# A cross-attention and feed-forward kernel on one core: the low-rank product as two float32r matmuls, and the first group's fills in another order

## The chip, the core and the metric

The kernel runs on one core of a Trainium2 chip. A time is the device time of one execution, in microseconds, as the slowest core sees it; here there is only one core. The engines are PE (TensorE: matmuls, and the transpositions that it does as matmuls against a unit matrix), DVE (VectorE), ACT (ScalarE), POOL (GpSimd) and SP (SyncE, which only issues DMAs here). Three separate executions were timed, and one more was run under the profiler.

## What is computed

All data is float32. `x` and `ctx` are 32 sequences of 64 tokens and 512 channels.

```python
def xattn(q, k, v, ...):
    y = x @ W.T + bias                        # each of q, k, v
    y = y + 0.1 * amp[0] * einsum('bhsdi,hij->bhsdj', y, interference)
    scores = einsum('bhqdm,bhkdm->bhqkm', qh, kh) / sqrt(dk)
    weights = softmax(scores, axis=3)
    out = einsum('bhqkm,bhkdm->bhqdm', weights, vh)
    return out @ Wo.T + bo

def ffn(h, W, b, A, B, gate_w, gate_b):
    out = h @ W.T + b
    selected = top_1(softmax(h @ gate_w.T + gate_b))      # one of the ranks 8, 16, 32, 64
    lora = (h @ A[:r].T) @ B[:, :r].T                     # r: the selected rank of the token
    return out + lora

x = x + xattn(layernorm(x), ctx, ctx)
x = x + ffn(layernorm(x))
```

There are 16 heads, 4 channels `m` and `dk` = 8.

## The kernel before

**Groups and units.** The 2048 tokens are cut into eight groups of four sequences (256 tokens, two tiles `j` of 128). A group's attention is done in eight units `u`: four sequences times two halves of the heads. `iteration(it)` on each engine walks through the units of one group, and the groups are handled as `ZERO` (group 0), six like ones (`usual`), `FINAL` (group 7) and `AFTER` (what is left of group 7). The instructions of all engines are written out by hand, each engine has its own program (`block.sync`, `gpsimd`, `scalar`, `vector`, `tensor`), and they meet at semaphores.

**Fills.** All the large products and transpositions that feed or follow the attention are called fills: named pieces of work that PE puts into one of the two PSUM banks of `fill`. `c0`, `c1` are the transpositions of the two tiles of `ctx`; `x0`, `x1` those of the normed `x` (`xn`); `q0`, `q1`, `k0` to `k3`, `v0`, `v1` the projections; `o0`, `o1` the output projection; `h0`, `h1` the transpositions of the second layer norm; `xa` the product with A and the gate weights; `xt` the transposition of the routed `xam`; `f0` to `f3` the feed-forward product with the low-rank product added. `W...` are transpositions of the weights of `o` and `f`. The tables `SLOTS`, `ZERO_SLOTS` and `LAST_SLOTS` say in which unit a fill is done, once before the exponentials' product (first row) and once behind it (second row). The order of names alone gives each fill its bank (even or odd place), the count of `fill_done` at which it is ready (`done`), and the count of `bank_drained` from which its bank is free (`free`) and at which it is emptied (`drained`). So PE, ACT and DVE walk through the same names: PE fills, ACT or DVE empties, and two fills later the bank is used again.

**Precision by parts.** A float32 product is made of three float32r products: high by high, low by high and high by low part (`three`, L977). ACT writes the high part of a fill (a copy to float32r), DVE the low part (`lo_part`, L685: the bank minus the high part), and `hi_made` counts the high parts that DVE waits for (`SPLIT`, `split`).

**The low-rank product.** `route` (L746 to L762) picks the rank and writes `xam`, two tiles of 64 columns, zero above the rank that was picked. PE transposes both tiles at once (`xt`, L1051), ACT copies the result to `xaT` (L521): rows 0 to 63 hold the first tile, 64 to 127 the second. `bT` holds B transposed, twice, one copy on each half of the rows. `out_lora` (L988) adds the product of 64 rows to the bank of `f`, in float32:

```python
def out_lora(j, bank):
    rows, cols = slice(j // 2 * NR, (j // 2 + 1) * NR), slice(j % 2 * (DM // 2), (j % 2 + 1) * (DM // 2))
    return mm(bank[:, 0:DM // 2], xaT[rows, :], bT[rows, cols], start=False, stop=True)
```

**The start.** ACT issues the loads of the five weights. SP issues those of the interference matrix, the biases (`bcol`, L355), A, the gate weights and B (L357 to L360), then `x` and `c` of group 0 and the biases that are needed as rows. PE first mixes the interference into the weights of k, q and v, twelve banks (L947), which go out as high and low parts. Then come four fills of weights, numbered by hand (`weight_bank`, `weight`): A and the gate weights transposed (agT, L954), B (bT, L958), the biases of q and k (bqk, L964) and that of v (bv, L968). DVE does a part of the permutation of `Wo` (`permute_wo`, L338) ahead of the low parts of v, then the layer norm of group 0. Then all engines do the fills of `BEFORE`, the `PREP` names: `c0`, `c1`, `x0`, `x1`, `k0` to `k3`, `q0`, `q1`. POOL does its half of `permute_wo`, clears `v_blk`, adds `bo` to `x`, and rounds the first keys and queries (`round_k` L417, `round_q` L422); PE's first scores (L1101) wait for that, DVE's masks (L720, L722) for the last evacuation.

**Inside a unit.** PE makes the scores (L1101), DVE their maxima (`top`, L878), PE transposes those (`turn`, L1117), DVE makes the shifts (`shift`, L887, L891), PE adds shifts and scores (`pick`, L1135, then L1138), ACT takes the exponentials (`prob`, L583), PE multiplies with the values in the next unit (L1079, L1086), and DVE divides (L824, L826). The layer norms are on DVE, with a square root by Newton steps (L618 to L629); POOL rounds keys and queries of the next sequence meanwhile.

Of the kernel before, what the change touches and what calls it, by code (L numbers as in the profile page):

```python
# [27 lines left out]
F32R = mybir.dt.float32r  # L28
# [5 lines left out]
P = 128  # L34
# [7 lines left out]
def xattn_ffn(nc, x, ctx, wq, bq, wk, bk, wv, bv, inter, amp, wo, bo, wf, bf, la, lb, gw, gb, out):  # L42
# [19 lines left out]
    WEIGHT_FILLS = 4  # L62

# [21 lines left out]
    SPLIT = ("c0", "c1", "x0", "x1", "h0", "h1", "H0") + LATE  # L85
    WEIGHT_SPLITS = 3 * KC
    STEP, STEP_SPLITS = len(ORDER), 6
    FIRST = WEIGHT_FILLS + len(PREP)
    SECOND = FIRST + len(OWN + PREP + LATE)
    assert WEIGHT_FILLS % 2 == 0  # L90
# [6 lines left out]
    class Iteration:  # L97
# [22 lines left out]
        def split(self, name):  # L120

            if self is BEFORE:
                before = WEIGHT_SPLITS
            elif isinstance(self.g, int) and self.g == 0:
                before = WEIGHT_SPLITS + 4
            elif self is AFTER:
                before = WEIGHT_SPLITS + 8 + len(LATE) + (NG - 2) * STEP_SPLITS + 3
            else:
                before = (self.g - 1) * STEP_SPLITS + (WEIGHT_SPLITS + 8 + len(LATE))
            return before + ([n for n in self.names if n in SPLIT].index(name) + 1)  # L130

# [10 lines left out]
    BEFORE = Iteration(-1, 1, True, False, WEIGHT_FILLS, ((PREP,), ((),)))  # L142
# [24 lines left out]
    with ExitStack() as stack:  # L167
# [38 lines left out]
        bT = sb("bT", [TT * NR, DM])  # L206
# [39 lines left out]
        xam = sb("xam", [P, TT, NR])  # L246
        xaT = sb("xaT", [TT * NR, P])
# [41 lines left out]

        weight_done = sem("weight_done")  # L290
# [54 lines left out]
        def _(sp):  # L345
# [53 lines left out]
        def _(pool):  # L399
# [36 lines left out]
            pool.wait_ge(mask_made, 3)  # L436
            for fills, step in ((QK[2:], round_k), (QK[:2], round_q)):
                for bank, count in BEFORE.last_drained(fills):
                    pool.wait_ge(bank_drained[bank], count)
                step(0, 0)  # L440

# [16 lines left out]

# [726 lines left out]
```

## Time and profile before

| | us |
|---|---|
| median of three executions | 588.72 (588.4 to 590.27) |
| the profiled execution | 590.97, of which the span is 589.2 |
| mean granted TensorE clock | 0.959 of 2.4 GHz |
| PE busy | 515.5 (87%) |
| DVE busy | 438.5 (74%) |
| ACT busy | 230.3 (39%) |
| POOL busy | 141.4 (24%) |
| first `top` of the first unit | 56.33 |
| from one like group to the next (`top` of the last unit, on the chain, at 304.41 and 368.11) | 63.7 |

The span goes from the first to the last instruction of the profile. Busy times overlap, so they don't add up; which engine sets the time in a stage is read from the waits there. The chain that ended last is followed back from the last instruction, at each step to what released it; by engine PE has 62% of the span on it, DVE 25%, ACT 6%, DMAs 3%.

### The profile page before, as it was taken

The page shows a single profiled execution, that of the slowest core. Times are in us where ns is not written, and L with a number is a line of the kernel's source. Part 1 is how long each engine was busy: PE and PEld are TensorE (multiplying, and loading weights), DVE is VectorE, ACT ScalarE, POOL GpSimd, SP SyncE. Part 2 cuts the span into 40 slices and gives each one's busy share as a digit, 9 for nine tenths or more (in the row PEclk, how much of TensorE's full clock was granted, in tenths as well). Part 3 has the DMA queues.
Part 4 walks back from the last instruction along what each step waited for, and adds up shares of the span by engine and source line. Part 5 has one row for each costly group of instructions (what it writes and reads, how often), then busy time and mean ns, then how long its engine had stood idle before and what let it go on. Part 6 is the DMA issues. An engine that isn't in the chain of part 4 may idle for free.

```text
span 589.2 us, 16061 instructions
## 1 busy us (share of the span) xinstructions
PE 515.5 (87%) x7010; PEld 442.9 (75%) x7010; DVE 438.5 (74%) x1068; ACT 230.3 (39%) x478; POOL 141.4 (24%) x115
## 2 busy tenths in 40 slices
PE   3767978899998999899989999999989999868856
PEld 3756767777887798778877788779877888757746
DVE  4853675888877787878987797778777886687752
ACT  2512245445532454335613553246332563433210
POOL 0414310307030421115030703042110603050010
PEclk9959898999999999999999999999989999998997
DMA  6920002002000100102000200110010000000000
GB/s 209 283 72 1 2 1 73 2 2 72 2 3 37 44 31 3 38 1 73 1 3 37 73 3 2 38 54 21 3 37 1 2 2 27 13 1 2 2 37 36
DMA packets 12637, 19.78 MB, mean 34 GB/s; under 512 B 3540, under 2 KB 3540, under 8 KB 12568
## 3 DMA queue, kind: packets, MB, share of 16 engines
q1 hardware_dynamic: 9928, 13.52, 7.1%
q10 hardware_dynamic: 2640, 5.24, 2.7%
q8 instruction: 55, 0.90, 0.7%
q14 instruction: 14, 0.11, 0.1%
HBM read 14.57 MB, written 4.19 MB: 32 GB/s over the span
## 4 chain that ended last, share of the span: by engine, by line
PE 62%; DVE 25%; ACT 6%; DMA 3%; issue 2%; POOL 0%; SPq 0%; ACTq 0%; DVEq 0%; POOLq 0%
PE fill L977 37%; PE s_exp L1138 7%; PE o_ps L1079 4%; PE o_ps L1086 3%; DVE top L878 3%; PE s_exp L1135 3%; DVE v_blk L734 3%; DVE half_vr L625 3%; ACT prob L583 2%; DVE rden L824 2%; DMA hT_xbo<-in_L_xattn_Wo_dram 2%; PE turn L1117 2%; PE fill L988 2%; DVE half_vr L627 2%; DVE st L606 2%
## 5 line engine op out<-in xcount | busy, mean ns | idle before, releaser
L583 ACT ACTIVATE prob<-s_exp 128x1024 f32<-128x1024 f32 x64 | 65.8, 1029 | 197.0 <-PE s_exp L1138 197.0
L417 POOL TENSOR_TENSOR k_top<-qk,chan_mask 128x1024 fp32r<-128x1024 f32 x32 | 61.1, 1909 | 205.8 <-ACT qk L500 166.0
L878 DVE TENSOR_REDUCE top<-s_max 128x16 f32<-128x1024 f32 x64 | 77.8, 1216 | 15.8 <-PE s_max L1101 15.4
L1138 PE MATMUL s_exp<-qk_masked 64*128 64x128 f32 x1024 | 73.6, 280 | 0.0
L455 POOL TENSOR_TENSOR x_y<-x_y,bf_row 128x512 f32<-128x512 f32 x16 | 20.1, 1281 | 199.5 <-DVE x_y L794 199.5
L1138 PEld LDWEIGHTS s_exp<-qk_masked 64*128 64x128 f32 x1024 | 64.2, 189 | 0.0
L824 DVE RECIPROCAL rden<-o_ps 128x128 f32<-128x128 f32 x64 | 61.2, 957 | 3.7 <-PE o_ps L1086 1.7
L500 ACT ACTIVATE qk<-fill,bqk 128x256 f32<-128x256 f32 x64 | 28.5, 471 | 70.1 <-PE fill L977 70.1
L554 ACT ACTIVATE qk_masked<-qk,chan_mask 128x256 f32<-128x256 f32 x124 | 55.6, 500 | 0.0
L1079 PE MATMUL o_ps<-prob,ones 128*32 128x128 f32 x1024 | 41.7, 281 | 5.1 <-ACT prob L583 3.8
L977 PE MATMUL fill<-cT_hi,wT_k_hi 128*128 128x256 f32 x128 | 40.1, 313 | 1.9 <-DVE cT_lo L685 1.9
L1086 PE MATMUL o_ps<-prob,v_blk 128*32 128x64 f32 x2048 | 40.8, 221 | 0.0
L891 DVE SCALAR_TENSOR_TENSOR shift<-turn,shift 8x128 bf16<-8x128 f32 x128 | 36.6, 286 | 3.1
L1079 PEld LDWEIGHTS o_ps<-prob,ones 128*32 128x32 f32 x1024 | 24.4, 110 | 19.0 <-issue 9.6
L977 PE MATMUL fill<-actT_hi,wT_q_hi 128*128 128x256 f32 x128 | 37.4, 292 | 0.9 <-DVE actT_lo L685 0.9
L734 DVE TENSOR_TENSOR v_blk<-fill,bv_row 64x256 f32<-64x256 f32 x64 | 27.0, 422 | 14.3 <-PE fill L977 13.7
L977 PE MATMUL fill<-cT_lo,wT_k_hi 128*128 128x256 f32 x128 | 37.5, 293 | 0.0
L977 PE MATMUL fill<-cT_hi,wT_k_lo 128*128 128x256 f32 x128 | 37.5, 293 | 0.0
L1086 PEld LDWEIGHTS o_ps<-prob,v_blk 128*32 128x32 f32 x2048 | 37.3, 111 | 0.0
L887 DVE TENSOR_SCALAR shift<-turn 128x128 bf16<-128x128 f32 x64 | 18.4, 288 | 24.9 <-PE turn L1117 24.4
L977 PE MATMUL fill<-actT_lo,wT_q_hi 128*128 128x256 f32 x128 | 36.0, 281 | 0.0
L977 PE MATMUL fill<-actT_hi,wT_q_lo 128*128 128x256 f32 x128 | 35.9, 280 | 0.0
(173 smaller groups left out, 1281.5 us busy)
## 6 DMA issues: line engine op xcount, KB each, us to landing
x_in<-in_x_dram SPq DMA_DIRECT2D x8, 512.0 KB, 4.1
c_in<-in_ctx_dram SPq DMA_DIRECT2D x8, 512.0 KB, 3.6
out_dram<-x_y SPq DMA_DIRECT2D x7, 512.0 KB, 2.8
qk<-in_L_xattn_Wk_dram ACTq DMA_DIRECT2D x1, 1024.0 KB, 5.5
qk_masked<-in_L_xattn_Wq_dram ACTq DMA_DIRECT2D x1, 1024.0 KB, 6.3
v_blk<-in_L_xattn_Wv_dram ACTq DMA_DIRECT2D x1, 1024.0 KB, 9.0
hT_xbo<-in_L_xattn_Wo_dram ACTq DMA_DIRECT2D x1, 1024.0 KB, 12.9
x_y<-in_L_ffn_W_dram ACTq DMA_DIRECT2D x1, 1024.0 KB, 15.6
```

The lines of the kernel that those rows point to most:

```text
L417: nc.gpsimd.tensor_tensor(k_top[b % 2][:], k_sb[par][:, :, toks].unsqueeze(2).broadcast_to([P, KC, M, S]), chan_mask[:].unsqueeze(1).unsqu ...
L500: last = nc.scalar.activation(dst[:, kb, :], bank[:, kbl * GT:(kbl + 1) * GT], ACT.Identity, bias=bqk[:, w, kb:kb + 1])
L554: return nc.scalar.activation(k_chan[b % 2][:, :, part], k_sb[par][:, :, toks], ACT.Copy, scale=chan_mask[:, part:part + 1])
L583: nc.scalar.activation(prob[:].rearrange("p a b c n -> p (a b c n)"), s_exp[:].rearrange("p a b c n -> p (a b c n)"), ACT.Exp, scale=SCALE)\
L734: last = nc.vector.tensor_tensor(dst[:, 0:3:2, :, m2 * DK:(m2 + 1) * DK], bank[rows, cols].rearrange("p (w h d) -> p w h d", w=2, d=DK), b ...
L824: nc.vector.reciprocal(rden[:], o_den.rearrange("p (a s) -> p a s", a=2)).then_inc(rden_done, 1)
L878: nc.vector.tensor_reduce(top[:, :, 0:2 * M], s_max[:].rearrange("p r k m s -> p r (k m) s"), AX.X, ALU.max)\
L891: last = nc.vector.scalar_tensor_tensor(shift[r0 + 32:r0 + 32 + 2 * M, :], turn[r0:r0 + 2 * M, 0:P], -1.0, shift[r0:r0 + 2 * M, :], ALU.mu ...
L977: last = mm(dst, a(i_), b(j_), start=(c == 0 and n_ == 0), stop=(c == KC - 1 and n_ == 2 and not more))
L1079: mm(o_den[strip, :], ones[:, window], prob[:, r, kbl, mp, :], start=(mp == 0), stop=(mp == 1), skip_group_check=True, tile_position=(0, s ...
L1086: last = mm(o_num[strip, a * S:(a + 1) * S], v_blk[:, b, h, window], prob[:, r, kbl, mp, a * S:(a + 1) * S], start=False, stop=(mp == 1), ...
L1138: last = mm(s_exp[:, r, kbl, mp, :], k_chan[b % 2][rows, kb, 2 * mp:2 * mp + 2].rearrange("p m s -> p (m s)"), q_par[b % 2][rows, kb].rear ...
```

## The change

Line numbers in the rows are those of the kernel before; in the changed kernel L947 is L969, L964 is L1007, L1015 is L1032, L977 is L976, L685 is L697, L878 is L905, and L988 stays.

**The low-rank product.** `xam` becomes four tiles of 64 columns: each token's 64 values twice, side by side. Its place is now the first quarter of `hT`, which is free by then. PE transposes 128 columns at a time, so there are two transpositions, and the bank holds, for each token tile, the values twice on 128 rows. ACT writes the high part of that (`xaT[0]`), DVE the low part (`xaT[1]`). B's two copies become one high part and one low part on the two halves of the rows (`b_parts`, float32r). `out_lora` is then two float32r matmuls of 128 rows, one with the high and one with the low part of `xaT`; their sum holds all four products of parts.

**The start.** The weight fills get names and stand in one list with the others, and the weights of k, q and v stand ahead of `bq`, `k0` and `ag`. The loads of `c` and `x` go from SP's queue to ACT's, behind the weights of k and of q; SP's loads of A, gate weights and B wait for `c`, and its rows of biases for `x`. DVE's layer norm comes behind `c1`, its part of `permute_wo` at the end. POOL rounds the first keys first, and clears `v_blk` behind the first queries.

```diff
-    WEIGHT_FILLS = 4
+    FIRST_NAMES = ("bq", "c0", "c1", "k0", "k1", "k2", "k3", "x0", "x1", "ag", "bv", "q0", "bt", "q1")
...
-    SPLIT = ("c0", "c1", "x0", "x1", "h0", "h1", "H0") + LATE
+    SPLIT = ("c0", "c1", "x0", "x1", "h0", "h1", "H0", "xt", "bt") + LATE
...
-        bT = sb("bT", [TT * NR, DM])
+        b_parts = sb("b_parts", [2 * NR, DM], F32R)
...
-        xam = sb("xam", [P, TT, NR])
-        xaT = sb("xaT", [TT * NR, P])
+        xam = hT_xbo[:, 0, 0:TT * 2 * NR].rearrange("p (j w r) -> p j w r", j=TT, w=2)
+        xaT = [sb(f"xaT_{part}", [2 * NR, TT, P], F32R)[:] for part in ("hi", "lo")]
...
+            sp.wait_ge(c_loaded, 16)
             sp.dma_start(ag_raw[0:NR, :], la).then_inc(ag_loaded, 16)
...
-            sp.wait_ge(w_loaded["q"], 16)
-            sp.dma_start(x_sb[:], x_t[0]).then_inc(x_loaded, 16)
-            sp.wait_ge(w_loaded["v"], 16)
-            sp.dma_start(c_sb[:], c_t[0]).then_inc(c_loaded, 16)
+            sp.wait_ge(x_loaded, 16)
...
-            permute_wo(pool, nc.gpsimd, 1).then_inc(wo_permuted, 1)
-            pool.wait_ge(weight_done, 3 * KC)
-            nc.gpsimd.memset(v_blk[:], 0.0).then_inc(tiles_zeroed, 1)
-            pool.wait_ge(row_loaded, 16 * 3)
-            pool.wait_ge(x_loaded, 16)
-            make_xbo(0, 0)
...
+            before_rounds(QK[2:], round_k)
+            pool.wait_ge(row_loaded, 16 * 3)
+            make_xbo(0, 0)
+            permute_wo(pool, nc.gpsimd, 1).then_inc(wo_permuted, 1)
+            before_rounds(QK[:2], round_q)
+            pool.wait_ge(weight_done, 3 * KC)
+            nc.gpsimd.memset(v_blk[:], 0.0).then_inc(tiles_zeroed, 1)
...
                     act.wait_ge(inter_loaded, 16 * (HB + 1))
+                    act.dma_start(c_sb[:], c_t[0]).then_inc(c_loaded, 16)
+                elif n == "v":
+                    act.dma_start(x_sb[:], x_t[0]).then_inc(x_loaded, 16)
...
-                    evac(it, name, lambda bank: nc.scalar.activation(xaT[:], bank[:, 0:P], ACT.Copy))
+                    act.wait_ge(fill_done, it.done(name))
+                    nc.scalar.activation(xaT[0], fill[:, it.bank(name), 0:TT * P].rearrange("p (j t) -> p j t", j=TT),
+                                         ACT.Copy).then_inc(hi_made, 1)
...
+                    if name == "bt":
+                        lo_part(b_parts[NR:], fill[NR:, bank, :], b_parts[NR:]).then_inc(bank_drained[bank], 1)
+                        return
+                    if name == "xt":
+                        lo_part(xaT[1], fill[:, bank, 0:TT * P].rearrange("p (j t) -> p j t", j=TT), xaT[0])\
+                            .then_inc(bank_drained[bank], 1)
+                        return
...
+            weight_los(0, "k")
+            do_fill(BEFORE, "c0")
+            do_fill(BEFORE, "c1")
+            dve.wait_ge(x_loaded, 16)
+            layer_norm(0, 0, x_sb, xn)
+            weight_los(1, "q")
+            do_fill(BEFORE, "x0")
+            do_fill(BEFORE, "x1")
+            do_fill(BEFORE, "bv")
+            weight_los(2, "v")
+            do_fill(BEFORE, "bt")
+            permute_wo(dve, nc.vector, 0).then_inc(wo_permuted, 1)
...
-                rows, cols = slice(j // 2 * NR, (j // 2 + 1) * NR), slice(j % 2 * (DM // 2), (j % 2 + 1) * (DM // 2))
-                return mm(bank[:, 0:DM // 2], xaT[rows, :], bT[rows, cols], start=False, stop=True)
+                cols = slice(j % 2 * (DM // 2), (j % 2 + 1) * (DM // 2))
+                for part in range(2):
+                    last = mm(bank[:, 0:DM // 2], xaT[part][:, j // 2, :], b_parts[:, cols], start=False, stop=(part == 1))
+                return last
...
+                if name == "bq":
+                    pe.wait_ge(bias_loaded, 16 * 3)
...
-                    last = tr(bank[:, 0:P], xam[:].rearrange("p j r -> p (j r)"), ident[:])
+                    for i in range(TT):
+                        last = tr(bank[:, i * P:(i + 1) * P], xam[:, i].rearrange("p w r -> p (w r)"), ident[:])
...
+            weights(0, "k")
             for name in BEFORE.names:
+                if name == "k0":
+                    weights(1, "q")
+                elif name == "ag":
+                    weights(2, "v")
                 do_fill(BEFORE, name)
```

On PE, at the start of the program, this stood before (the banks `s_max` and `s_exp` take the mixed weights of k, q and v, whose raw forms lie in `qk`, `qk_masked` and `v_blk`; `prob` holds A and B, `bcol` the biases):

```order
L947 MATMUL s_max<-qk 128x128 x8
L947 MATMUL s_exp<-qk 128x128 x8
L947 MATMUL s_max<-qk,qk_masked 128x128 x8
L947 MATMUL s_exp<-qk,qk_masked 128x128 x8
L947 MATMUL s_max<-qk,v_blk 128x128 x8
L947 MATMUL s_exp<-qk,v_blk 128x128 x8
L954 MATMUL fill<-ident,prob 128x68 x4
L958 MATMUL fill<-ident,prob 128x128 x4
L964 MATMUL fill<-bcol,qk 128x2 x4
L968 MATMUL fill<-qk,bcol 128x128 x4
L1015 MATMUL fill<-ident,c_in 128x128 x8
L1019 MATMUL fill<-ident,xn 128x128 x8
```

And this stands there now, up to the first products of the keys:

```order
L969 MATMUL s_max<-qk 128x128 x8
L969 MATMUL s_exp<-qk 128x128 x8
L1007 MATMUL fill<-bcol,qk 128x2 x4
L1032 MATMUL fill<-ident,c_in 128x128 x8
L969 MATMUL s_max<-qk,qk_masked 128x128 x8
L969 MATMUL s_exp<-qk,qk_masked 128x128 x8
L976 MATMUL fill<-cT_hi,wT_k_hi 128x256
```

The biases of q and k and the transpositions of `c` have moved ahead of the weights of q; A, B and the weights of v have moved behind the keys.

On DVE, in unit 6 of a like group, this stood before, from the last instruction of the routing on:

```order
L762 TENSOR_TENSOR xam<-xa,more 128x2x32
L878 TENSOR_REDUCE top<-s_max 128x2x8 [waits scores_done]
L685 TENSOR_TENSOR oT_lo<-o_sb,oT_hi 128x2x64 [waits o_hi]
L887 TENSOR_SCALAR shift<-turn 128x128 [waits max_turned]
L891 SCALAR_TENSOR_TENSOR shift<-turn,shift 8x128 [waits shift_hi]
```

And this stands there now (`xam` is told by the name of the tile that it lies in, `hT_xbo`):

```order
L758 TENSOR_TENSOR hT_xbo<-xa,more 128x4x32
L905 TENSOR_REDUCE top<-s_max 128x2x8 [waits scores_done]
L697 TENSOR_TENSOR oT_lo<-o_sb,oT_hi 128x2x64 [waits o_hi]
L697 TENSOR_TENSOR xaT_lo<-fill,xaT_hi 128x256 [waits hi_made]
L914 TENSOR_SCALAR shift<-turn 128x128 [waits max_turned]
L918 SCALAR_TENSOR_TENSOR shift<-turn,shift 8x128 [waits shift_hi]
```

The routing is twice as wide, and the low part of `xt` has come in ahead of the shift, with a wait for ACT's high part.

## Rows read from the trace of the kernel before

**Rows 1.** Windows: busy time of each engine, then granted clock, DMA share, GB/s.
```profile
57.00:64.00 7.00, 6.50 (x23) 4.35 (x23) 4.33 (x11) 1.00 (x2) 4.50 (x4) 0.52 0.00 0
```

**Rows 2.** Timeline of the start, PE and SP: start, length, instruction, idle time before.
```profile
7.28 0.51 SPq L355 DMA_DIRECT2D bcol<-in_L_xattn_bv_dram  x1
9.43 3.71 PE L947 MATMUL s_max<-qk 128*128 128x128 f32 x16 [2.27 <-DVE qk L673]
12.97 1.95 PE L947 MATMUL s_exp<-qk 128*128 128x128 f32 x16
29.72 1.06 PE L1015 MATMUL fill<-ident,c_in 128*128 128x128 f32 x4
55.79 0.50 PE L1101 MATMUL s_max<-k_top,q_top 64*128 64x256 f32 x4 [3.15 <-POOL q_top L422]
```

**Rows 3.** DMA issues of the first 40 us: KB, us to landing.
```profile
bcol<-in_L_xattn_bq_dram SPq DMA_DIRECT2D x1, 2.0 KB, 3.1
bcol<-in_L_xattn_bk_dram SPq DMA_DIRECT2D x1, 2.0 KB, 8.6
bcol<-in_L_xattn_bv_dram SPq DMA_DIRECT2D x1, 2.0 KB, 11.8
```

**Rows 4.** Start: ACT and DVE in the timeline, and the instructions of line L338.
```profile
22.62 0.67 ACT L535 ACTIVATE wT_v_hi<-s_exp 128x256 fp32r<-128x256 f32 x1
25.25 2.02 DVE L685 TENSOR_TENSOR wT_v_lo<-s_exp,wT_v_hi 128x256 fp32r<-128x256 f32 x4
25.83 0.40 ACT L526 ACTIVATE agT<-fill 128x272 f32<-128x272 f32 x1 [2.55 <-PE fill L954]
52.67 0.84 ACT L500 ACTIVATE qk<-fill,bqk 128x256 f32<-128x256 f32 x2 [2.00 <-PE fill L977]
53.61 1.22 DVE L720 TENSOR_TENSOR qk_masked<-qk,chan_mask 128x1024 f32<-128x1024 f32 x1 [13.10 <-ACT qk L500]
56.33 1.22 DVE L878 TENSOR_REDUCE top<-s_max 128x16 f32<-128x1024 f32 x1
...
L338 DVE COPY qk<-hT_xbo x8: 272/488/505, 20.3 to 23.0; 128x128 f32<-128x128 f32 x8
```

**Rows 5.** The chain that ended last, in a middle group: start, length, what.
```profile
354.13 0.33 PE s_exp L1135 x8
355.65 1.62 PE fill L977 x12
357.26 0.11 PE fill L1051
360.06 0.63 PE fill L988 x2
...
369.63 1.41 PE fill L977 x12
371.03 0.17 PE fill L988
373.07 2.99 PE fill L977 x12
```

**Rows 6.** Timeline of the same group: DVE, POOL and PE around unit 7.
```profile
362.96 0.42 DVE L769 TENSOR_TENSOR x_y<-fill,x_y 128x256 f32<-128x256 f32 x1 [1.71 <-PE fill L988]
364.42 1.89 POOL L417 TENSOR_TENSOR k_top<-qk,chan_mask 128x1024 fp32r<-128x1024 f32 x1 [3.21 <-PE s_max L1101]
364.48 1.84 DVE L625 TENSOR_TENSOR half_vr<-rstd 128x2 f32<-128x2 f32 x1
369.30 0.33 PE L1117 MATMUL turn<-ident,top 128*128 128x128 f32 x1 [1.73 <-DVE top L878]
```

**Rows 7.** Timeline, DVE and POOL at unit 6; then the chain, a later group.
```profile
356.05 0.41 DVE L762 TENSOR_TENSOR xam<-xa,more 128x16 f32<-128x16 f32 x3
358.31 1.90 POOL L417 TENSOR_TENSOR k_top<-qk,chan_mask 128x1024 fp32r<-128x1024 f32 x1 [20.70 <-ACT qk L500]
...
433.48 2.56 PE fill L977 x12
```

More of the change, by code:

```diff
@@ L428, in round_qk, with before_rounds @@
                 round_q(b, par)
-            permute_wo(pool, nc.gpsimd, 1).then_inc(wo_permuted, 1)
-            pool.wait_ge(weight_done, 3 * KC)
-            nc.gpsimd.memset(v_blk[:], 0.0).then_inc(tiles_zeroed, 1)
-            pool.wait_ge(row_loaded, 16 * 3)
-            pool.wait_ge(x_loaded, 16)
-            make_xbo(0, 0)
-            pool.wait_ge(mask_made, 3)
-            for fills, step in ((QK[2:], round_k), (QK[:2], round_q)):
+            def before_rounds(fills, step):
                 for bank, count in BEFORE.last_drained(fills):
@@ L700, in _ @@
                     last.then_inc(weight_drained, 1)
-            dve.wait_ge(x_loaded, 16)
-            layer_norm(0, 0, x_sb, xn)
-            dve.wait_ge(tiles_zeroed, 4)
-            for m2 in range(2):
-                windows = ones[m2 * S:(m2 + 1) * S, :].rearrange("p (w c) -> p w c", w=3)
-                nc.vector.memset(windows[:, 0:3:2, m2 * DK:(m2 + 1) * DK], 1.0).then_inc(ones_made, 1)
-            n = WEIGHT_FILLS - 1
-            dve.wait_ge(fill_done, n + 1)
-            dst, src = v_order(bv_row[:], fill[:, n % 2, :])
-            nc.vector.tensor_copy(dst[0], src[0])
-            nc.vector.tensor_copy(dst[1], src[1]).then_inc(bank_drained[n % 2], 1)
-            dve.wait_ge(bank_drained[n % 2], n // 2 + 1)
-            dve.wait_ge(row_loaded, 16 * 3)
-            dve.wait_ge(ones_made, 2)
             def mask_qk(b, par):
@@ L786, in do_fill @@
                 dve.wait_ge(fill_done, it.done(name))
-                if name[0] == "v":
+                if name == "bv":
+                    dst, src = v_order(bv_row[:], fill[:, bank, :])
+                    nc.vector.tensor_copy(dst[0], src[0])
+                    nc.vector.tensor_copy(dst[1], src[1]).then_inc(bank_drained[bank], 1)
+                elif name[0] == "v":
+                    if it is ZERO and j == 0:
+                        dve.wait_ge(tiles_zeroed, 4)
                     v_evac(j)(fill[:, bank, :]).then_inc(bank_drained[bank], 1)
@@ L805, in do_fill @@
                     add_out(j, fill[:, bank, :]).then_inc(bank_drained[bank], 1)
-            for name in BEFORE.names:
-                do_fill(BEFORE, name)
+            for m2 in range(2):
+                windows = ones[m2 * S:(m2 + 1) * S, :].rearrange("p (w c) -> p w c", w=3)
+                nc.vector.memset(windows[:, 0:3:2, m2 * DK:(m2 + 1) * DK], 1.0).then_inc(ones_made, 1)
+            weight_los(0, "k")
[10 more added lines that the diff above has]
+            permute_wo(dve, nc.vector, 0).then_inc(wo_permuted, 1)
+            dve.wait_ge(bank_drained[BEFORE.bank("bv")], BEFORE.drained("bv"))
+            dve.wait_ge(row_loaded, 16 * 3)
+            dve.wait_ge(ones_made, 2)
             for bank, count in BEFORE.last_drained(QK):
@@ L925, in _ @@
             pe.wait_ge(ident_made, 1)
-            def weight_bank(n):
-                if n >= 2:
-                    pe.wait_ge(bank_drained[n % 2], n // 2)
-                return fill[:, n % 2, :]
             pe.wait_ge(spread_made, 1)
@@ L938, in _, with weights @@
             pe.wait_ge(mix_made, KC)
-            for w, name in enumerate("kqv"):
+            def weights(w, name):
                 pe.wait_ge(w_loaded[name], 16)
@@ L1000, in needs @@
                         pe.wait_ge(bank_drained[it.bank(n_)], it.drained(n_))
-                if name[0] == "W":
+                if name == "bq":
+                    pe.wait_ge(bias_loaded, 16 * 3)
+                    for kb in range(KC):
+                        last = mm(bank[:, 2 * kb:2 * kb + 2], mix[:, kb, :], bcol[:, 0:2, kb], start=True, stop=True)
+                elif name == "bv":
+                    for kb in range(KC):
+                        last = mm(bank[:, kb * P:(kb + 1) * P], bcol[:, 2, kb:kb + 1].broadcast_to([P, P]), mix[:, kb, :],
+                                  start=True, stop=True)
+                elif name == "ag":
+                    pe.wait_ge(ag_loaded, 16 * (2 + TT))
+                    for c in range(KC):
+                        last = tr(bank[:, c * NA:(c + 1) * NA], ag_raw[:, c * P:(c + 1) * P], ident[0:NA, 0:NA])
+                elif name == "bt":
+                    for c in range(KC):
+                        last = tr(bank[:, c * P:(c + 1) * P], b_raw[:, c].rearrange("p j r -> p (j r)"), ident[:])
+                elif name[0] == "W":
                     if name == "Wo0":
```

95 lines of the change are left out of this document (44 added, 51 removed).

## The prediction

> **What bounds the kernel now.** I read the windows first (busy time and granted clock by stretch), then the timeline of the first 57 us, then the chain that ended last in a middle group, then the waits around it. The kernel has a start of some 56 us, in which weights, biases, `c` and `x` become the first queries and keys, and then eight groups that PE and DVE hand to each other, six of them alike and 63.7 us long. The start is where time lies idle: DVE's first `top` stands at 56.33 [rows 4]. From 57 to 64 the granted clock was 0.52, so mostly the lower of its two levels, 1.2 GHz [rows 1], after PE had waited 3.15 for the first rounded queries, to 55.79 [rows 2]. In a middle group the reader is to see in [rows 5] that the chain runs on PE through `f0` and `f1`, over to DVE, and back to PE for `f3` and the next group's `o0`; `f2` is not on it, because PE then waits 1.73 us for DVE's `top` [rows 6].
>
> **The low-rank product (out_lora, L988), in each of six like groups.** Before, it is one float32 matmul on 64 rows, run as two passes: 0.63 us between the products of `f0` and of `f1` [rows 5]. After, it is two float32r matmuls of the shape of L977, of which twelve take 1.41 us [rows 5], so 2 x 0.118 = 0.235.
> - `f0`: 0.63 - 0.235 = 0.40 saved, on the chain.
> - `f1` and `f3`: there the old passes share the array with the `pick` and score matmuls that follow. From the last product of `f3` to the next group's first matmul it is 373.07 - 371.03 = 2.04; the same way without a low-rank product is 355.65 - 354.13 = 1.52 [rows 5]. So the old one costs 0.52 there, and 0.52 - 0.235 = 0.28 is saved at each.
> - `f2`: 0.40 saved on PE, but it turns into a longer wait for `top` (1.73 becomes some 2.1): nothing.
> - `xt`: a second transposition, the first takes 0.11 of the chain [rows 5]; I take 0.13, lost on the chain.
> - DVE's new low part of `xt` (128x256, one operand in PSUM; as L769 of that shape 0.42, [rows 6]) stands ahead of `shift` in unit 6 and waits for ACT's copy, which is twice as wide. It holds `shift` up by some 0.4. Its cover: PE has `f0` and `f1` to do before it wants `shift`, and DVE itself waits 1.71 for `f1` [rows 6]. Of these 1.71, 0.67 go to the earlier `f1` and 0.4 to the delay; if the cover were gone, the 0.4 would be on the chain. The routing's instructions on `xam` get twice as wide: three take 0.41 now [rows 7], so between nothing and 0.4 more, I take 0.15. They end at 356.46, and PE reads them at 357.26 [rows 5, 7]: nothing.
>
> Behind `f1` stands DVE's Newton step, and it is pinned by POOL: L625, a tiny piece (three larger ones of the routing take 0.41 together, [rows 7]), took 1.84 from 364.48, while POOL's `k_top` ran from 364.42 for 1.89 [rows 6]. `k_top` starts when PE has done the scores behind `f1`, so it moves by what they move: 0.40 + 0.28 - 0.13 = 0.55. With `f3` a group gains 0.55 + 0.28 = **0.83**, six groups **5.0**. Bounds: 0.55 (nothing at `f3`) and 1.2 (all three at 0.40 and no transposition), so 3.3 to 7.2.
>
> The Trainium skill, "TensorEngine Tiling (Array Packing)", section "Key Properties", lets matmuls on different row tiles run in parallel; taken at its word, the old 64-row product would hide the whole 0.33 of `pick` at `f1` and `f3`, would cost 0.30 and not 0.52, and the six groups would gain 2.6 less. The row shows 2.04 against 1.52, and the sum goes by it.
>
> **The last groups.** The last iteration handles the seventh group's products with other slots; its bounds are 0 and one group's 0.83, I take 0.2, since there ACT's copy of `xt` comes behind its masks. At the very end nothing covers the new steps: transposition 0.13, wider copy 0.2 (256 columns take ACT 0.42, [rows 4], against 128), the low part 0.42, less 0.40 for the first product: **0.4 lost**.
>
> **The start.** The fills are now in the order bq, c0, c1, k0 to k3, x0, x1, ag, bv, q0, bt, q1, with the weights of k, q and v ahead of bq, k0 and ag. So PE does keys while `x` is normed, and waits for A and B (in place at 25 us, [rows 4]) only when it has other work behind it. But bq is first, and it waits for all three bias loads. The third is issued at 7.28 and lands 11.8 later, at 19.1; the first landed in 3.1, alone on the rings, the second in 8.6 [rows 2, 3]. The loads of `c`, `q` and `x` that now fill ACT's ring meanwhile are as large as those before, so I take 19.1; its bounds are 10.4 (7.28 + 3.1) and some 20.
> - The weights of k end where they end now, 12.97 + 1.95 = 14.9 [rows 2]. PE waits 4.2 for the biases. As its clock fell soon after the wait of 3.15 [rows 1, 2], I take it to fall here too, and to be back some 5.5 us later, a little less than the 6.7 it took there (7 us at 0.52).
> - From 19.1, at the lower clock: bq, eight passes as a bank of weights has, at most 1.85, with 2 columns instead of 128, taken as 1.5; c0 and c1 1.06 each; first bank of q 3.71 / 2 = 1.85, then at the full clock three at 1.95 / 2 less their overlap, 0.9 each [rows 2]: 27.3. k0 to k3 4 x 1.41: 32.95. x0, x1 0.55 each (half of 1.06): 34.05. Four banks of v: 37.65. ACT's two activations of 0.67 behind the last bank, about 1.2, and agT 0.40 [rows 4]: 39.25, where q0 may start. q0 2.82, ACT's evacuation 0.84 [rows 4], q1 2.82, evacuation 0.84: 46.6. The same evacuation ended at 53.5 [rows 4].
> - DVE beside it: the layer norm and the low parts of q lie under k0 to k3. From bv (PE done at 39.0) eleven pieces of 0.5 [rows 4] lead to 44.6, then the permutation of `Wo`, eight copies of 0.272 to 0.488 [rows 4]: 46.8 to 48.5, I take 47.7. So DVE, not q1, is last by a little. The masks start at 47.7 against 53.61 and lead to `top` in 1.8 to 2.7 (L720 1.22 and half of it, or 56.33 - 53.61, [rows 4]): about 49.7. **6.6 gained.** POOL's permutation and clearing of `v_blk` move off the path.
> - In the first unit PE waits 2.0 for the queries and 1.5 for `top`, about as long together as the one wait before, so I let the clock fall as it did from 57 to 64 [rows 1]: nothing.
>
> **The sum.** -6.6 - 5.0 - 0.2 + 0.4 = -11.4. The profiled execution took 590.97 us, with a span of 589.2, so it would be 579.6; it stands 2.25 above the median of the three runs, 588.72, of which 1.4 is one fall of the clock (below). Against the median the forecast is **577.3 us**.
>
> **Rivals.**
> - *The biases land by 14.9.* PE then neither waits 4.2 nor runs 5.5 us at the lower clock (2.7 lost): 6.9 more, **570.4**. For it: the first load took only 3.1. Against: the second, 8.6. In the Trainium skill, "DMA: Bandwidth & Descriptors", section "Queues, rings and completion order", an engine empties a whole packet of a ring before it turns to the next, so a load of tiny elements would pass in a few turns; that is this rival, and the 11.8 of the third load [rows 3] speaks against it. Chance 0.15.
> - *The clock stays up in the first unit*, as two short waits need not do what a long one did. From 57 to 64 the clock gave away half of 6.7 us [rows 1]: 3.4 more, **573.9**. Chance 0.2.
> - *The groups give nothing.* With `f2` shorter, PE's wait for `top` grows from 1.73 to 2.1. In one of six groups the clock fell in it, and twelve matmuls of `f3` took 2.56 at 433.48 instead of 1.41 [rows 7]; with the rest that group lost 1.4. If it falls in three or four groups more, the 5.0 are gone: **582.3**. Chance 0.13.
> - *Slower.* The routing's instructions on `xam` read two SBUF operands, as L625 does. They end at 356.46, 1.85 before POOL's `k_top` starts at 358.31 [rows 7]. If routing came that much later, they would stand behind `k_top`, 1.90, and `q_top`, half as large and so some 0.95, in each of seven groups: 20, so **597.3**. It decides from 1.85 us on; the change moves routing by 0.15 against POOL. Chance 0.03. The Trainium skill, "SBUF — State Buffer", section "Who interferes with whom", states this conflict for two SBUF inputs against a reading GpSimd; L625 agrees.
>
> **How the numbers follow.** Forecast 0.46, its own range 574.5 to 580.5 (six groups 3.3 to 7.2, DVE's end 46.8 to 48.5); rivals 0.15, 0.2, 0.13, 0.03; 0.03 for an end within 0.3%, which is about what a measurement of this kernel can tell from no change. The range 569.5 to 583.5 takes in the two faster rivals and the one at 582.3. Faster 0.94, same 0.03, slower 0.03.
>
> **What would show it.** PE waiting for a DMA of `bcol` ahead of the first bq matmul, until about 19; the first `top` near 49.7; L988 as two matmuls of 0.12 apart; the period of the like groups at 62.9 instead of 63.7; a longer wait before `turn` in unit 7; the low part of `xt` some 0.4 long ahead of `shift`, and no PE wait for `shift` in unit 6. A first `top` near 43 would be the first rival. An unchanged period would make the sum of the groups wrong, and a `top` after 53 that of the start.

## The result, and the profile after

The changed kernel takes **574.86 us** (median of 4 runs, 574.23 to 576.17) against 588.56 (587.72 to 590.27): ratio 0.9757, 95% interval 0.9733 to 0.978. The forecast was 577.3. Its profiled execution took 576.17 us with a span of 574.4, 14.8 less than the 589.2 before. The tops on DVE's timeline cut the span into parts (unit 7 is the last unit of a group):

| part of the span, us | before | after | difference | forecast |
|---|---|---|---|---|
| to the first `top` | 56.33 | 44.51 | -11.8 | -6.6 |
| from there to `top` of unit 7, group 0 | 56.65 | 56.60 | 0 | 0 |
| six like groups, unit 7 to unit 7 | 379.87 | 374.60 | -5.3 | -5.0 |
| last iteration, unit 7 to unit 7 | 64.24 | 66.11 | +1.9 | -0.2 |
| tail | 32.1 | 32.6 | +0.5 | +0.4 |

The total is nearer to the forecast than its terms are: the start gave 5.2 more, the last iteration took 2.1 more, and the groups agree only because two errors cancel.

Windows of the kernel after, in the columns of [rows 1] (granted clock third from the end): the first unit, one like group, the last iteration.
```profile
45.00:52.00 7.00, 6.08 (x18) 4.18 (x20) 4.32 (x11) 0.16 (x1) 5.72 (x5) 0.53 0.00 0
291.00:295.00 4.00, 4.00 (x38) 3.78 (x38) 3.17 (x8) 0.00 (x0) 0.00 (x0) 0.57 0.11 42
513.00:524.00 11.00, 10.03 (x102) 9.13 (x103) 8.18 (x26) 2.73 (x6) 0.00 (x0) 0.53 0.01 1
```
The first answers to [rows 1]: in the first unit the clock falls to its lower level, 1.2 GHz, as before. It also falls behind `turn` of unit 7 in two like groups (at 291 and 417; before the change in one, at 433); below, "a fall" is such a drop to the lower level. The last iteration stays slow from 513.1 to 523.3, where the kernel before did from 528.3 to 535.2:
```profile
528.00:536.00 8.00, 5.32 (x66) 4.39 (x67) 7.03 (x19) 2.37 (x5) 0.00 (x0) 0.57 0.01 2
```

The start on PE's timeline, then the bias loads in the list of DMA issues (KB, us to landing), answering to [rows 2, 3]:
```profile
16.15 1.05 PE L1007 MATMUL fill<-bcol,qk 128*128 128x2 f32 x8 [0.41 <-DMA bcol<-in_L_xattn_bv_dram]
42.94 0.50 PE L1126 MATMUL s_max<-k_top,q_top 64*128 64x256 f32 x4 [2.14 <-POOL q_top L416]
45.79 0.47 PE L1142 MATMUL turn<-ident,top 128*128 128x128 f32 x1 [1.32 <-DVE top L905]
```
```profile
bcol<-in_L_xattn_bq_dram SPq DMA_DIRECT2D x1, 2.0 KB, 3.7
bcol<-in_L_xattn_bk_dram SPq DMA_DIRECT2D x1, 2.0 KB, 5.3
bcol<-in_L_xattn_bv_dram SPq DMA_DIRECT2D x1, 2.0 KB, 8.9
```
PE waits 0.41 us for the third bias, not 4.2, and its clock stays at 1.00 until 45. DVE's timeline, for [rows 4]:
```profile
39.10 1.56 DVE L334 COPY qk<-hT_xbo 128x128 f32<-128x128 f32 x8
41.90 1.97 DVE L715 TENSOR_TENSOR qk_masked<-qk,chan_mask 128x1024 f32<-128x1024 f32 x1 [1.25 <-ACT qk L501]
44.51 1.22 DVE L905 TENSOR_REDUCE top<-s_max 128x16 f32<-128x1024 f32 x1
```
The permutation's eight copies take 1.56, and the masks wait 1.25 for ACT's evacuation of q1 (ends 41.68): q1 is last, not DVE.

The chain that ended last, in a like group (start, length, what), for [rows 5]:
```profile
214.94 0.24 PE s_max L1126 x4
215.18 1.61 PE fill L976 x12
...
218.29 1.42 PE fill L976 x12
219.71 0.24 PE fill L988 x2
219.95 1.40 PE fill L976 x12
221.35 0.25 PE fill L988 x2
221.60 0.02 issue
221.63 0.42 DVE x_y L767
...
223.35 1.76 DVE half_vr L639
...
229.60 0.23 PE fill L988 x2
...
231.35 1.82 PE fill L976 x7
```
L988 now is two matmuls of 0.12. From `f3`'s product to the next group's first matmul it is 231.35 - 229.60 = 1.75 instead of 2.04. In the kernel before, `f1`'s twelve products stood on the chain of the group of [rows 5] as
```profile
360.69 1.61 PE fill L977 x12
```
Around it on the timeline, for [rows 6]:
```profile
218.07 0.42 DVE L697 TENSOR_TENSOR xaT_lo<-fill,xaT_hi 128x256 fp32r<-128x256 f32 x1 [0.64 <-ACT xaT_hi L523]
223.19 1.90 POOL L411 TENSOR_TENSOR k_top<-qk,chan_mask 128x1024 fp32r<-128x1024 f32 x1 [2.46 <-PE s_max L1126]
227.88 0.33 PE L1142 MATMUL turn<-ident,top 128*128 128x128 f32 x1 [1.93 <-DVE top L905]
```
The low part of `xt` costs DVE 0.64 of waiting and 0.42; PE does not wait for `shift` in unit 6. The wait ahead of `turn` is 1.93. The period is 62.48 (`top` of unit 7 at 164.12 and 226.60), against 63.69. Of the six periods from unit 7 to unit 7 the first (63.01, before 63.98) and the sixth (60.17, before 61.12) differ by what else those groups do, and both sixth ones hold a fall; below, "periods" are the four between.

### The profile page after: what moved, and what is told of

Read it like the earlier page. It is cut to its first block, busy times and chain, and to the rows that moved or that the text cites. A ratio compares the mean times of both kernels' runs of the same rounds, so it can differ in the third digit from the quotient of the medians.

```text
span 574.4 us, 16084 instructions
## 1 busy us (share of the span) xinstructions
PE 505.4 (88%) x7018; PEld 440.8 (77%) x7018; DVE 438.4 (76%) x1077; ACT 230.6 (40%) x478; POOL 139.3 (24%) x115
## 4 chain that ended last, share of the span: by engine, by line
PE 64%; DVE 23%; ACT 7%; DMA 3%; issue 2%; SPq 0%; DVEq 0%
PE fill L976 37%; PE s_exp L1163 8%; PE o_ps L1104 4%; PE s_exp L1160 3%; PE o_ps L1111 3%; DVE top L905 3%; ACT prob L595 3%; DVE v_blk L729 3%; DVE half_vr L639 2%; DVE rden L851 2%; PE turn L1142 2%; DVE rstd L641 2%; DMA bcol<-in_L_xattn_bv_dram 2%; PE fill L1064 2%; DVE st L618 2%
## 5 line engine op out<-in xcount | busy, mean ns | idle before, releaser
L905 DVE TENSOR_REDUCE top<-s_max 128x16 f32<-128x1024 f32 x64 | 77.9, 1216 | 18.0 <-PE s_max L1126 17.6
L976 PE MATMUL fill<-cT_hi,wT_k_hi 128*128 128x256 f32 x128 | 38.9, 304 | 1.9 <-DVE cT_lo L697 1.9
L976 PE MATMUL fill<-actT_hi,wT_q_hi 128*128 128x256 f32 x128 | 37.6, 294 | 1.7 <-DVE actT_lo L697 0.9
L976 PE MATMUL fill<-cT_lo,wT_k_hi 128*128 128x256 f32 x128 | 36.5, 285 | 0.0
L976 PE MATMUL fill<-cT_hi,wT_k_lo 128*128 128x256 f32 x128 | 36.5, 285 | 0.0
L976 PE MATMUL fill<-actT_lo,wT_q_hi 128*128 128x256 f32 x128 | 35.9, 281 | 0.0
L976 PE MATMUL fill<-actT_hi,wT_q_lo 128*128 128x256 f32 x128 | 35.9, 280 | 0.0
L416 POOL TENSOR_TENSOR q_top<-qk,par_mask 128x512 fp32r<-128x512 f32 x32 | 33.4, 1044 | 6.5 <-ACT qk L501 6.5
```

The costliest lines, as they stand in the source:

```text
L416: nc.gpsimd.tensor_tensor(q_top[b % 2][:], q_sb[par][:, :, toks].unsqueeze(2).broadcast_to([P, KC, 2, S]), par_mask[:].unsqueeze(1).unsque ...
L905: nc.vector.tensor_reduce(top[:, :, 0:2 * M], s_max[:].rearrange("p r k m s -> p r (k m) s"), AX.X, ALU.max)\
L976: last = mm(dst, a(i_), b(j_), start=(c == 0 and n_ == 0), stop=(c == KC - 1 and n_ == 2 and not more))
```

## The experiments

"First top" is the start of DVE's first `top`. Times are medians of 4 to 12 runs. The kernels ran in four sets, each beside runs of the kernel before (medians 589.2, 589.7, 590.5 and 589.55), and a ratio is to those.

**The two halves of the change.** `order_only`: the changed kernel with the old product put back.
```diff
...
-for part in range(2):
-    last = mm(bank[:, 0:DM // 2], xaT[part][:, j // 2, :], b_parts[:, cols], start=False, stop=(part == 1))
...
+return mm(bank[:, 0:DM // 2], xaT[rows, :], bT[rows, cols], start=False, stop=True)
...
```


> The changed kernel with the old low-rank product (64 rows, float32, one matmul a tile, one transposition). Theory: the start and the product are two separate gains; this one keeps the start's: the biases land near 8.9 us, the first top at 44.5 (56.3 in the kernel before), and the like groups stay at the old period of 63.7 us, with f1's twelve products in 1.6 us behind the float32 weight load. Time 588.6 - 11.8 = about 577. Rival: part of the shorter period comes from the new order (how the groups are entered); then the period is 63.3 or less and the time under 574. If the last iteration loses its 2.8 us here too, they belong to the order or to the clock, not to the product, and the time is nearer 579.

578.02 us, ratio 0.9789 (0.9751 to 0.9827). First top 44.61, periods 63.71 to 63.74: the theory, 1 us later. Its last iteration took 64.55, so the 1.9 us lost there do not belong to the order. Its chain of waits in a like group (L962 are the products, L973 the old low-rank matmul):
```profile
218.46 0.63 PE fill L973 x2
219.09 1.61 PE fill L962 x12
...
220.95 0.39 PE fill L973
...
231.47 0.66 PE fill L962 x2
```
`f1`'s twelve products take 1.61 behind the float32 product on 64 rows, and 1.40 behind the new one on 128. Twelve products right behind the scores, which are float32r on 64 rows, take 1.61 too (215.18 in the changed kernel's chain above): the 64 rows are enough for that, without float32.

`lora_only`: the kernel before with the new product and the old order.
```diff
...
-weight(1, (bT[:], lambda b: b))
+act.wait_ge(fill_done, 2)
+nc.scalar.activation(b_parts[:], fill[:, 1, :], ACT.Copy).then_inc(b_hi, 1)
...
-    last = tr(bank[:, 0:P], xam[:].rearrange("p j r -> p (j r)"), ident[:])
+    for i in range(TT):
+        last = tr(bank[:, i * P:(i + 1) * P], xam[:, i].rearrange("p w r -> p (w r)"), ident[:])
...
```


> The kernel before with the new low-rank product alone (128 rows, high and low parts, two float32r matmuls; the weights and the first group's c and x in the old order; B's low part is made in the start, before the first layer norm). Theory: the period is 62.5 us instead of 63.7 (six times -1.2), of which 0.2 is f1 no longer starting behind a float32 weight load; the first top stays at 56.3 to 56.8; the tail costs 0.5 more and the last iteration between 0 and 2.8: 588.6 - 7.3 + 0.5 + (0 to 2.8) = 581.8 to 584.6. Rival, the prediction's own terms: 0.83 a group, period 62.9, 584.2 plus what the last iteration loses, up to 587.

587.55 us, ratio 0.9957 (0.9934 to 0.9979): less than either theory. The first top is at 56.38 and two periods are 62.44 and 62.46, but the other two are 63.97 and 63.99, the sixth is 60.19 where the kernels below show 58.6, and the last iteration took 66.09. In each of these three groups the clock falls right behind the wait ahead of `turn` in unit 7; timeline, then windows:
```profile
301.85 0.33 PE L1133 MATMUL turn<-ident,top 128*128 128x128 f32 x1 [1.93 <-DVE top L891]
```
```profile
302.00:307.00 5.00, 5.00 (x44) 4.64 (x44) 3.77 (x10) 0.32 (x1) 0.00 (x0) 0.66 0.18 68
```
So the product's work gets 1.22 us a group cheaper, and a fall of the clock, 1.53 us, takes more than that back wherever one comes.

**Is it that wait?** `lora_warm` is `lora_only`, and `warm_groups` the changed kernel, with idle matmuls in the wait (they write columns of a PSUM bank that nothing reads; `warm(n)` issues n).
```diff
...
+if u == UG - 1 and it.prep and it.post:
+    warm(9)
 pe.wait_ge(max_done, g * UG + (u + 1))
```


> The new low-rank product alone in the old order (589.2 before, 587.55 with the product alone), with the 9 idle matmuls in unit 7 of the like groups. Theory: the product saves its 1.22 us in each like group, and the drops of the clock (three groups of 64.0 in the profile of the product alone, one of 65.1 in the kernel before) took most of that back; with the wait filled all periods are 62.46: 587.55 - 3 x 1.53 = 583.0. Rival: the drops are not a matter of this wait; 587.5.

583.66 us, ratio 0.9899 (0.9873 to 0.9925), periods of 62.43 and 62.44, the sixth 58.62: the theory.

> The changed kernel with 9 idle matmuls of 128x384 (some 1.6 us) ahead of the wait for top in unit 7 of each of the six like groups, where PE stands idle for 1.93 us. Theory: the drops of the clock in the like groups all begin in this wait (1.73 us before the change, 1.93 now); with it filled, none is left, and every period is 62.47 us instead of 62.47 or 64.0. The changed kernel's profile has two such groups: 574.9 - 2 x 1.53 = about 572. Rival: the drops come from another wait (1.18 us ahead of the transpositions of x); then periods of 64.0 remain and the time stays at 574.9, or 0.3 a group more where the idle matmuls overrun the wait.

572.1 us, ratio 0.9695 (0.967 to 0.972), periods 62.43 to 62.48, none of 64.0, the sixth 58.63. Both kernels show that the falls in the like groups hang on this wait. In the last like group (group 6) unit 7 has no such wait: there the nine matmuls stand in PE's way, and the next `top` comes 7.9 after that of unit 7 instead of 6.3. Both kernels carry these 1.6 us, and so does `all_new` below.

**The end.** `warm_end`: idle matmuls in the waits of the last iteration and the tail.
```diff
...
+if not it.prep:
+    warm(32 if it is AFTER else {"h0": 20, "h1": 5}.get(name, 0))
 pe.wait_ge(normed[1], ...)
...
+if it is FINAL:
+    warm(4)
 needs("xt")
```


> The changed kernel with idle matmuls of 128x384 in the four waits of the end: 20 ahead of h0 (3.78 us idle) and 5 ahead of h1 (1.38) in the last iteration, 4 ahead of its first low-rank products (1.06), 32 ahead of the last h1 (5.64). Theory: the last iteration lost its 2 us against the kernel before (units 4 to 7: 9.54 instead of 7.40 for u5 to u6) to a half-speed stretch of 10.2 us where before it was 6.8; with the waits filled it stays at full speed, u5 to u6 is 7.4 to 7.9, and more comes back than was lost, as the kernel before has such a stretch too: 3 to 4.5 us there, and 2 to 3 in the tail, where the products of j = 2 and 3 run at half speed: 574.9 - 6.5 = about 568. Rival: the 2 us are the new wait for the low part of xaT (1.06) and the matmuls around it, not the clock; then u5 to u6 stays near 9, and only the tail gains: 572.

568.91 us, ratio 0.9647 (0.9623 to 0.9671). The last iteration takes 63.67 instead of 66.11, u5 to u6 7.43 instead of 9.54, the tail 29.4 instead of 32.6; the clock is 1.00 from 505 to 516 and from 552 to 566. The theory; the new wait for the low part is not what cost the 2 us.

**The first unit.** `warm_start`:
```diff
...
 pe.wait_ge(weight_drained, 3 * KC)
+warm(12)
...
+if first:
+    warm(7)
 pe.wait_ge(max_done, g * UG + (u + 1))
```


> The changed kernel with 19 idle matmuls of 128x384 into a part of a PSUM bank that nobody reads: 12 behind q1, ahead of the first scores, and 7 ahead of the first wait for top; about 0.16 us each, so that they end inside the two waits of 2.14 and 1.32 us. Theory: the clock falls at 44.8 because of these two waits; filled, it stays at full speed through v0 (12 products at 0.43 us, half speed, now), and 3 to 3.5 us of the start go: about 571.5. Rival: the fall comes from the later short stretches (turn, or the transposed rows of Wo) and stays; then the time is that of the changed kernel, 574.9, or up to 0.5 more for the added matmuls.

574.06 us, ratio 0.9719 (0.9679 to 0.9759): not the 571.5, and within the spread of the changed kernel. The clock stayed at 1.00 from 45 to 52, so the two waits together bring the first fall:
```profile
45.00:52.00 7.00, 6.56 (x53) 5.08 (x52) 6.65 (x15) 1.28 (x3) 6.68 (x6) 1.00 0.00 0
```
From the first to the second `top` it took 6.74, and 7.95 to 9.16 in the kernels with the changed order and no idle matmuls there. But the first top came 0.5 later (45.02), as the third bias landed 0.5 later (PE's first `bq` matmul at 16.64), and in this kernel three of the four periods, not one, were 64.0 (63.95 to 64.01), though the sixth was 58.66. The first fall was named rightly; what it costs is lost among the others while those are free to come.

**When the biases land.** `ab_early` takes SP's wait for `c` away from A's loads, `bias_late` puts it ahead of the biases, `bias_first` takes away the wait for the weights of k ahead of them.
```diff
-sp.wait_ge(c_loaded, 16)
 sp.dma_start(ag_raw[0:NR, :], la).then_inc(ag_loaded, 16)
```


> The changed kernel without SP's wait for c ahead of the loads of A, the gate and B, so that they are issued straight behind the three bias loads, as in the kernel before. Theory A (what the prediction took for the bias loads' lateness): the short transfers share the queue, the biases land at 11 us or later, PE waits longer at the bias fill (0.41 us now), and the start is 1 to 5 us later: 576 to 580. Theory B (SP's queue works in the order of issue, and the biases stand ahead): the biases land near 8.9 as now, the first top stays at 44.5, time 574.5 to 575.5.

575.79 us, ratio 0.9745 (0.9707 to 0.9783). The third bias landed in 9.4 us instead of 8.9, as far as other kernels with the changed order differ (8.9 to 9.5): theory B for the loads. But its top was at 46.63: `bq` started 0.5 later (16.64), and the granted clock was 0.66 from 17 to 22, which is 1.7 lost; together they account for the 2.1. In `warm_start` `bq` started at 16.64 as well, behind a longer wait (1.58 instead of 1.09), and the clock stayed up, so nothing here ties this fall to the loads.

```diff
+sp.wait_ge(c_loaded, 16)
 for w, b_ in enumerate((bq, bk, bv)):
...
-sp.wait_ge(c_loaded, 16)
 sp.dma_start(ag_raw[0:NR, :], la).then_inc(ag_loaded, 16)
```


> The changed kernel with SP's wait for c ahead of the bias loads instead of behind them, so that they are issued at 11 us instead of 6.2. Theory (the prediction's own chain, with the landing it assumed): they land near 19 to 20, PE waits 3 to 4.5 us at the bias fill, the clock falls there, and the first top is at 49.7 instead of 44.5: 574.9 + 5 = 580. Rival: they land quicker, as the weights of k and c are through by then, at 16 as now; 574.9. Second rival: the 3 us of lateness are hidden by the load of q and v behind them, and the first top moves by 1 to 3 us only: 576 to 578.

584.42 us, ratio 0.9902 (0.9879 to 0.9925), worse than all three. Issued at 11.18, the third bias took 13.0 and landed at 24.2; first top 55.34. List of DMA issues, PE's timeline and the windows:
```profile
bcol<-in_L_xattn_bv_dram SPq DMA_DIRECT2D x1, 2.0 KB, 13.0
```
```profile
24.23 1.87 PE L1007 MATMUL fill<-bcol,qk 128*128 128x2 f32 x8 [9.34 <-DMA bcol<-in_L_xattn_bv_dram]
```
```profile
19.00:30.00 11.00, 5.77 (x27) 5.77 (x28) 2.11 (x4) 1.72 (x4) 0.00 (x0) 0.53 0.82 225
```
From 16.15 to 24.23 are 8.1, and half of the 5.8 us that PE then worked at the lower level are 2.9: 11.0, where the top moved by 10.8. The prediction's chain (landing, then half of the slow stretch) is right at full price; nothing hides it. The landing itself was again misjudged, 24.2 against the 19 to 20 of the theory.

```diff
-sp.wait_ge(w_loaded["k"], 16)
 for w, b_ in enumerate((bq, bk, bv)):
```


> The changed kernel without SP's wait for the weights of k ahead of the three bias loads, so that they are issued some 3 us earlier, beside that load. Theory: they land by 13 us, PE's wait of 0.41 us at the bias fill goes, and the weights of k have 2 us in hand (PE waits for the mixing matrix until 9.4): first top at 44.0 to 44.5, 574.4 to 574.9. Rival: the biases' 2048 small elements, now beside the load of k, hold it up past 9.4, and the whole start is later by what it is late: 576 or more.

574.26 us, ratio 0.973 (0.9708 to 0.9752); first top 43.81. Issued at 3.70, it took this long:
```profile
bcol<-in_L_xattn_bv_dram SPq DMA_DIRECT2D x1, 2.0 KB, 3.6
```
PE's wait is gone, and though the loads of the interference came 0.36 us later (PE starts on the weights of k at 9.73, not 9.37), the first top comes 0.70 earlier. The 0.6 between the medians is within the spread of the runs.

**Everything together.** `all_new`: early biases and idle matmuls in all waits named above, in three more of group 0 and in two more of the last iteration; `all_old`: the same around the old product, with fewer where its waits are shorter.

> The changed kernel with idle matmuls of 128x384 in every wait of PE of a microsecond or more (start 10 and 6, group 0: 4, 5 and 9, unit 7 of the like groups 9, last iteration 20, 5, 7, 4 and 7, tail 32) and the biases issued ahead of the weights of k. Theory: the clock stays at full speed outside the first matmuls and the last few us, and the gains found one by one add up: 574.9 - 2.8 (groups) - 6.0 (end) - 3.4 (start and group 0) - 0.6 (biases) = about 562; every period 62.47. Rival: the gains overlap, as the time at which the clock falls shifts with the start, and some idle matmuls overrun their waits: 565 to 567.

564.62 us (564.47 to 565.28), ratio 0.9568 (0.9543 to 0.9593): between theory and rival. All periods are 62.46 to 62.49. Windows of the stretch from 40 to 560, clock 1.00:
```profile
40.00:560.00 520.00, 489.82 (x6945) 425.05 (x6944) 413.70 (x1008) 214.68 (x448) 130.74 (x94) 1.00 0.07 21
```


> The same idle matmuls and the same early biases around the old low-rank product (8 in place of 9 in unit 7, 2 and 3 in place of 7 and 7 in the last iteration, none ahead of its low-rank products, as the waits are shorter there). Theory: with the clock held, the two products differ by what their work costs: six groups of 63.7 less 1.22 each = 7.3, the last iteration 0.35 and the tail 0.45 the other way: 6.5 us more than all_new, some 568.5. Rival: part of the 1.22 a group was the clock or the waits: then 565 to 567.

571.3 us, ratio 0.968 (0.9654 to 0.9706), periods 63.70. With the clock held, the product is worth 571.3 - 564.6 = 6.7 us, the theory being 6.5: 1.02 to 1.24 in each of six groups, 0.16 in the last iteration (64.80 to 64.64; 0.3 without the idle matmuls that stand in PE's way in group 6, 1.5 and 1.6), and -0.46 in the tail.

**Newton.** The wait ahead of `turn` stands behind DVE's Newton pieces. `newton_first` is `all_new` with these between `f0`'s and `f1`'s additions, and without idle matmuls in unit 7 of the like groups.
```diff
...
 for name in it.slots[1][u]:
+    if name == "f1" and urgent:
+        norms(it, u)
     do_fill(it, name)
...
-if urgent:
+if urgent and "f1" not in it.slots[1][u]:
     norms(it, u)
```


> all_new with DVE's eleven small Newton pieces of unit 6 between its additions of f0 and f1 instead of behind f1 (and without the 9 idle matmuls of unit 7, whose wait should go). Theory: what the new product could not move is a DVE chain pinned by POOL: in all_new the pieces start at 217.58, two of them take 1.75 and 0.96 instead of 0.16 beside POOL's k_top from 218.80, and top of unit 7 is at 222.21, for which PE waits 1.9 us. Started at 216.5, eleven by 0.2 us end at 218.7, before k_top; top comes at 219.2 and PE's wait goes: 1.9 us less in each of the five groups that have this step, period 60.5 instead of 62.47, 564.6 - 9.6 = about 555. Rival: the pieces are slow for another reason, or POOL's q_top before them (to 216.3) holds them up as well; then a part of the wait stays, period 61.5 to 62.5, 560 to 564.6.

**553.3 us** (552.56 to 553.71), ratio 0.9381 (0.9352 to 0.941), the fastest kernel of this study. Its timeline:
```profile
217.66 0.16 DVE L640 SCALAR_TENSOR_TENSOR rstd<-half_vr,rstd 128x2 f32<-128x2 f32 x1
217.77 1.90 POOL L410 TENSOR_TENSOR k_top<-qk,chan_mask 128x1024 fp32r<-128x1024 f32 x1 [2.42 <-PE s_max L1144]
```
The last of the twelve pieces runs 0.1 us ahead of POOL; each takes 0.16 or 0.17. Periods are 60.43 to 60.45, the theory: 2.0 less each, the wait of 1.9 and a little more. The six together gained 10.1, which is 2.0 for each of the five groups that have this wait. (The first gained 3.1 and the sixth lost 1.1, as `top` of unit 7, by which they are measured, has itself moved ahead.) The last iteration gained 1.7; 1.6 of that are the idle matmuls of group 6, which no longer stand in PE's way. The start lost 1.0 (first top 44.36), as `bq` began 1.0 later (16.11); why, no run here says.

## Why the prediction was right, and where not

That the time came within the forecast's range is in part luck: the start alone missed by 5.2, more than the 2.8 from the forecast down to the range's end, and the last iteration missed by 2.1 the other way. (The two spreads from which the range is said to follow give 574.2 to 579.8, not 574.5 to 580.5; the time lies in both.)

- **Start, -6.6 forecast, -11.8 measured. The step that failed is the landing of the biases**, "I take 19.1", because ACT's ring held as much as before. They landed at 16.15, between the forecast and the first rival (14.9, top near 43), and PE's wait of 0.41 did not bring the clock down. Put into the prediction's own chain, 3.0 earlier and without its 2.75 of half speed, q1's evacuation ends at 40.9 (measured 41.68), and DVE is done at 42.0, or 40.5 with the permutation's 1.56 in place of 3.1 (measured 40.66). `bias_late` shows the chain's price to 0.2 us. Why it landed in 8.9 and not in 11.8 stays open; `ab_early` shows that it is not the loads of A, gate and B behind it. A smaller miss: masks to top took 2.6, not 2.0. (In the kernel before the granted clock was 0.53 from 26 to 44; the forecast had halved those times already.)
- **The first unit.** The clock fell as the forecast let it, and the rival in which it stays up was wrong; `warm_start` shows that the two waits bring it down. That the way from there to unit 7 came out alike (56.65 and 56.60) says little for the forecast's nothing: `lora_only`, with the old order, took 54.7, and the other kernels with the changed order and no idle matmuls in it 53.8 to 55.2. No run takes that apart.
- **Six groups, -0.83 each forecast, -1.22 measured in a period without a fall.** `f0` gave 0.39 (0.40 forecast), `f3` 0.29 (0.28), `xt` took 0.11 (0.13); `f2` gave nothing and its wait grew. Mis-sized was the stretch from `f1` to POOL's `k_top`, 3.73 before and 3.24 after: 0.49, of which the product is 0.28 and 0.21 is `f1`'s twelve matmuls, slow behind the old product on 64 rows. Then 0.19 came from Newton: as POOL starts later against it, one piece more gets in ahead, and one less stands behind. With `xt` taken off these are 1.25, against the 1.22 of the period. "Pinned by POOL" held, and `newton_first` shows the pin itself.
- The Trainium skill, "TensorEngine Tiling (Array Packing)", section "Key Properties", lets different tiles work in parallel, by which the prediction's sum would have lost 2.6. The 0.29 at `f3` speaks against it. The same section says that changing the tiling mode drains the engine; `f1`'s 1.61 against 1.40 points that way, and so does the 1.61 behind the float32r scores; whether it is a drain, no run here shows.
- **The third rival, falls of the clock, came in part.** It had the place right (the wait before `turn`, 1.73 to 1.93) and was given as an alternative; it is a term. In the profiles a wait of 1.72 to 1.73 (the kernel before, `order_only`) was followed by a fall in 1 of 10 groups, and one of 1.93 (seven kernels with the new product and no idle matmuls in it) in 16 of 35. The changed kernel's profile has two such groups, at 1.53 each, and the kernel before one; `lora_only` and `warm_start` have three. With the 1.9 that the last iteration lost, that is why the product alone gave 1.65 us, while its work is worth 6.7.
- **Last iteration, -0.2 forecast, +1.9 measured.** The term missed was the clock, not the work. The work did gain (0.16 to 0.3, `all_new` against `all_old`); the clock stayed at its lower level for 10 us instead of 7, and `warm_end` gives all of that back. No row of the prediction looked there.
- **Tail, +0.4 forecast, +0.5 measured**, by the steps named. The slower rival did not come: routing kept its place ahead of `k_top`.

Open: which group a fall comes in. With equal waits of 1.93, it came in some groups and not in others, and not always in the same ones from kernel to kernel.

## What to carry to other kernels

Before an edit that shortens work ahead of a wait, read the granted clock behind that wait: PE standing idle a little longer can cost more than the edit saves, and matmuls into an unread part of a bank tell at once whether it does. Load small things that the first work needs ahead of the big ones, not beside them. When a wait grows, look for what it waits for; here moving twelve tiny DVE instructions ahead of a POOL instruction gave 10.1 us in the six groups, where the new product's work gave 7.0.

## What was not expected of the hardware

- A load of 2 KB in 4-byte elements, the third of three, took 3.6 us beside the weights of k alone (issued at 3.70), 8.9 beside `c`, `x` and the weights (7.22), 11.8 beside the four other weights (7.28) and 13.0 issued at 11.18, with most of these under way. What in them sets the time, no run separates.
- A wait of 1.93 us brought the clock to its lower level in 16 of 35 groups, at 1.53 us each. With matmuls in the waits it stayed at 1.00, and the runs came closer together: 564.47 to 565.28, against 574.23 to 576.17.
- Twelve float32r matmuls took 1.61 us behind a float32 matmul on 64 rows, and 1.40 behind one of their own shape; behind float32r matmuls on 64 rows they took 1.61 as well.
- Small DVE pieces that took 1.75 and 0.96 beside POOL's `k_top` and `q_top` take 0.16 each ahead of them. The Trainium skill, "SBUF — State Buffer", section "Who interferes with whom", says that a DVE instruction with two SBUF inputs contends with a GpSimd instruction that reads SBUF. The rows agree.
